# Six buffers for the weighted rows of an expert tile, the expert biases held in SBUF, and other orders of the routing steps

**Profile.** How to read it: one execution, slowest core, us unless ns; L and a number is a source line. 1 busy time by engine, 2 the same in 40 slices (tenths; PEclk the granted TensorE clock), 3 DMA queues, 4 the chain that set the end, 5 groups by cost and what they waited for, 6 DMA issues and landing times.

```text
span 310.3 us, 6136 instructions
## 1 busy us (share of the span) xinstructions
PE 271.9 (88%) x2042; PEld 244.8 (79%) x2042; DVE 112.5 (36%) x357; ACT 91.7 (30%) x281; POOL 107.3 (35%) x119
## 2 busy tenths in 40 slices
PE   8998889995872499999999999999999999999910
PEld 8886767784751398999999999999999998889900
DVE  4799684668476673211111211111111111121100
ACT  3005524634222032332222222333233322222200
POOL 4278834814077675421111111011111111113130
PEclk9999999999695589999999999999999999999975
DMA  7976999999999424799999799989999998872210
GB/s 248 387 203 208 282 313 302 278 321 388 393 391 393 131 87 111 168 347 380 376 361 325 242 308 305 301 241 264 256 292 332 314 293 267 272 239 22 29 20 13
DMA packets 50706, 80.71 MB, mean 260 GB/s; under 512 B 3984, under 2 KB 22688, under 8 KB 50688
## 3 DMA queue, kind: packets, MB, share of 16 engines
q1 hardware_dynamic: 45008, 73.21, 72.3%
q0 software_dynamic: 4736, 6.13, 10.4%
q10 hardware_dynamic: 944, 1.13, 1.1%
HBM read 62.42 MB, written 18.04 MB: 259 GB/s over the span
## 4 chain that ended last, share of the span: by engine, by line
DMA 40%; PE 33%; issue 8%; DVE 6%; POOL 4%; POOLq 2%; SPq 2%; ACT 1%; ACTq 0%; DVEq 0%
DMA out<-space 33%; PE ps L1368 10%; PE ps L1381 9%; DMA space<-in_x_tok 3%; PE ps L1153 2%; PE ps L1163 2%; DMA x_rows<-xa 2%; PE ps L1224 2%; PE ps L1199 2%; POOL x_sorted L345 2%; PE ps L1212 2%; DVE stats L752 1%; POOL rstd L475 1%; DVE kspace L834 1%; DMA space<-x_rows,who_id 1%
## 5 line engine op out<-in xcount | busy, mean ns | idle before, releaser
L555 POOL DMA_INDIRECT out<-space x25 | 38.9, 1555 | 141.1 <-DVE space L1060 78.0
L1368 PEld LDWEIGHTS ps<-space,wslots 128*128 128x128 f32 x544 | 64.5, 195 | 4.2 <-DVE space L1015 2.2
L708 ACT ACTIVATE space<-ps,wslots 128x128 f32<-128x128 f32 x136 | 38.9, 369 | 96.5 <-PE ps L1368 96.5
L1368 PE MATMUL ps<-space,wslots 128*128 128x128 f32 x544 | 65.2, 279 | 2.0 <-DVE space L1015 2.0
L1381 PE MATMUL ps<-wslots,space 128*128 128x256 f32 x272 | 61.5, 379 | 0.0
L1381 PEld LDWEIGHTS ps<-wslots,space 128*128 128x128 f32 x272 | 50.4, 190 | 6.1
L1054 DVE SCALAR_TENSOR_TENSOR eqw<-space,mine 128x4 f32<-128x4 f32 x25 | 5.5, 220 | 76.6 <-DMA out<-space 76.6
L1368 PEld LDWEIGHTS ps<-space,kspace 128*128 128x128 f32 x256 | 29.8, 192 | 1.0 <-DVE space L1015 0.7
L1368 PE MATMUL ps<-space,kspace 128*128 128x128 f32 x256 | 30.0, 275 | 0.3 <-DVE space L1015 0.3
L708 ACT ACTIVATE space<-ps,kspace 128x128 f32<-128x128 f32 x64 | 18.3, 369 | 40.2 <-PE ps L1368 40.2
L1381 PE MATMUL ps<-kspace,space 128*128 128x256 f32 x128 | 29.0, 379 | 0.0
(11 more groups left out here) (157 smaller groups left out, 294.5 us busy)
## 6 DMA issues: line engine op xcount, KB each, us to landing
wslots<-in_w1exp SPq DMA_DIRECT2D x17, 1028.0 KB, 7.4
wslots<-in_w2exp SPq DMA_DIRECT2D x17, 1024.0 KB, 9.9
x_sorted<-blank SPq DMA_DIRECT2D x1, 10600.0 KB, 41.4
kspace<-in_w1exp SPq DMA_DIRECT2D x8, 1028.0 KB, 6.8
kspace<-in_w2exp SPq DMA_DIRECT2D x8, 1024.0 KB, 8.9
space<-x_sorted SPq DMA_DIRECT2D x22, 132.5 KB, 3.7
space<-in_x_dim SPq DMA_DIRECT2D x5, 384.0 KB, 9.1
space<-in_x_tok SPq DMA_DIRECT2D x4, 384.0 KB, 9.1
```

The source lines that it names most:

```text
L555: pool.indirect_dma_start(out=out[:, :], out_offset=bass.IndirectOffsetOnAxis(ap=xg[:, k, AT_TOK:ROW_W].bitcast(u32), axis=0), in_=ysb[:, ...
L708: o = A.activation(hid[:, k % 2, fc, :], ps[:, 2 * (k % 2) + half, f * P:(f + 1) * P], ACT.Gelu, bias=wslot(k)[:, b1_at(fc):b1_at(fc) + 1])
L1368: o = mm(ps[:, 2 * (k % 2) + half, f * P:(f + 1) * P], wslot(k)[:, w1_at(c, fc):w1_at(c, fc) + P], xgT[:, k % 2, c, :], start=(c == 0), st ...
```

**Timings so far.**

- median of three runs: 313.76 us (311.87 to 314.46)
- profiled execution: time, span: 312.15 us, 310.3 us
- busy: TensorE, its weight loads, VectorE, ScalarE, GpSimd: 271.9, 244.8, 112.5, 91.7, 107.3 us
- DMA in the span: 80.71 MB, mean 260 GB/s
- DMA in four slices from 100.8 to 131.9 us: 131, 87, 111, 168 GB/s
- mean granted clock of TensorE: 0.943 of full speed
- largest shares of the chain that ended last: DMA out<-space 33%, PE L1368 10%, PE L1381 9%

**Reference program.**

```python
def reference(x, ...):
    h = tok(x)                        # 16x16 patches -> layernorm(768) -> W, b -> layernorm(256)
    h = h + attn(layernorm(h))        # 16 heads of 16, power-law causal-type mask, softmax, projection
    h = h + ffn(layernorm(h))
    return h

def ffn(x, keys, w1, b1, w2, b2, rw, rb):      # E = 16 experts, TOP_K = 4, F = 1024
    dist2 = jnp.sum((x[:, :, None, :] - keys) ** 2, axis=-1)
    logits = -dist2 + jnp.einsum('bld,ed->ble', x, rw) + rb
    topv, topi = jax.lax.top_k(logits, TOP_K)
    w = jax.nn.softmax(topv, axis=-1)
    hidden = jax.nn.gelu(jnp.einsum('bld,efd->blef', x, w1) + b1, approximate=False)
    exp_out = jnp.einsum('blef,edf->bled', hidden, w2) + b2
    sel = jnp.take_along_axis(exp_out, topi[..., None], axis=2)
    return jnp.sum(w[..., None] * sel, axis=2)
```

**Change tried.** ysb gets six buffers in place of two, one per slot of the ring. The matmuls of the bias (weights_T, bias_rows) and what feeds them go; the 16 bias rows are broadcast to all partitions of SBUF, over the space of Vblk, and VectorE adds the weighted bias row of the tile's expert at the eviction. So h is stored to out as soon as attention is added to it. The sixth weight load waits until x_rows is stored, the notes are stored by ScalarE's queue at the end of routing, and the routing steps choose, normal, positions, take_hT, the expert counts and one group of scatters stand in another order; the logits' shift is computed with a reciprocal on VectorE.

```diff
-        Vblk = sb("Vblk", [P, B, PAIRS, VW])
+        vspace = sb("vspace", [P, B * PAIRS * VW])
+        Vblk = vspace[:, :].rearrange("p (b a n) -> p b a n", b=B, a=PAIRS)
+        b2_rows = vspace[:, 0:E * D]
...
-        ysb = space[:, _o + 2 * D + 2 * F:_o + 4 * D + 2 * F].rearrange("p (k n) -> p k n", k=2)
-        _o += 4 * D + 2 * F
+        ysb = space[:, _o + 2 * D + 2 * F:_o + (2 + RING) * D + 2 * F].rearrange("p (k n) -> p k n", k=RING)
...
             for i in range(RING):
                 if i == RING - 2:
                     sp.wait_ge(s_ps, B)
+                if i == RING - 1:
+                    sp.wait_ge(rows_out, 16 * ROW_TILES)
                 sp.dma_start(w1_runs(i), w1exp[i, :, :, :].rearrange("u p n -> p u n")).then_inc(w1_in[i], 16)
                 sp.dma_start(w2_runs(i), w2exp[i, :, :, :].rearrange("u p n -> p u n")).then_inc(w2_in[i], 16)
-            for t0, t1 in GROUPS:
-                sp.wait_ge(rows_ready, t1)
-                for t in range(t0, t1):
-                    sp.dma_start(x_notes[t * P:t * P + rows_of(t), :], xa[0:rows_of(t), t, D:ROW_W]).then_inc(notes_out, 16)
             for t in range(ROW_TILES):
-                sp.wait_ge(b2_out, t + 1)
+                sp.wait_ge(pr_out, t + 1)
                 sp.dma_start(out[t * P:t * P + rows_of(t), :], h[0:rows_of(t), t, :]).then_inc(out_set, 16)
+            sp.wait_ge(o_ps, B // 2)
+            sp.dma_start(b2_rows, b2.rearrange("e n -> (e n)").partition_broadcast(P)).then_inc(b2_in, 16)
...
-            scatter(pool, 1, (0, 1))
+            scatter(pool, 1, (0,))
             inverse_std(3, *GROUPS[2])
-            scatter(pool, 1, (2, 3))
+            scatter(pool, 1, (1, 2, 3))
...
-                    in_=ysb[:, k % 2, :], in_offset=None, compute_op=ALU.add).then_inc(added, 16)
+                    in_=ysb[:, k, :], in_offset=None, compute_op=ALU.add).then_inc(added, 16)
...
-                    if t == last_attn(t1) + 2:
-                        take_hT(t0, t1)
...
                 o.then_inc(pt_ready, 1)
+                for t0, t1 in GROUPS:
+                    if t == last_attn(t1) + 2:
+                        take_hT(t0, t1)
                 if t + 1 < B // 2:
                     softmax_exp(t + 1)
...
+            act.wait_ge(rows_ready, ROW_TILES)
+            for t in range(ROW_TILES):
+                act.dma_start(x_notes[t * P:t * P + rows_of(t), :], xa[0:rows_of(t), t, D:ROW_W]).then_inc(notes_out, 16)
...
-            def normal(t0, t1):
+            def shift_logits(t0, t1):
                 n = t1 - t0
                 ts = slice(t0, t1)
+                dve.wait_ge(var_ready[3], t1)
+                link(V.tensor_scalar(norm2[:, ts], mv[3][:, ts, 1], EPS, None, ALU.add))
+                link(V.reciprocal(norm2[:, ts], norm2[:, ts]))
+                link(V.tensor_tensor(norm2[:, ts], norm2[:, ts], mv[3][:, ts, 1], ALU.mult))
+                V.scalar_tensor_tensor(out=lbx[:, ts, :], in0=norm2[:, ts, None].broadcast_to([P, n, E]), scalar=-float(D),
+                                       in1=lbias[:, None, :].broadcast_to([P, n, E]), op0=ALU.mult, op1=ALU.add).then_inc(lbx_ready, n)
+
+            def normal(t0, t1):
                 std_known(3, t1)
-                link(V.tensor_tensor(norm2[:, ts], mv[3][:, ts, 1], rstd[3][:, ts], ALU.mult))
-                link(V.tensor_tensor(norm2[:, ts], norm2[:, ts], rstd[3][:, ts], ALU.mult))
-                V.scalar_tensor_tensor(out=lbx[:, ts, :], in0=norm2[:, ts, None].broadcast_to([P, n, E]), scalar=-float(D),
-                                       in1=lbias[:, None, :].broadcast_to([P, n, E]), op0=ALU.mult, op1=ALU.add)
                 for t in range(t0, t1):
                     norm(3, xa[:, t, 0:D], h[:, t, :], t).then_inc(x2_ready, 1)
...
                 dve.wait_ge(lg_ps, t1)
+                dve.wait_ge(lbx_ready, t1)
+                std_known(3, t1)
...
-                    for lag, parts in ((3, (place,)), (2, (normal, choose)), (1, (residual,))):
+                    for lag, parts in ((3, (place,)), (2, (choose, normal)), (1, (residual, shift_logits))):
...
             residual(*GROUPS[2])
             place(*GROUPS[1])
+            shift_logits(*GROUPS[2])
+            choose(*GROUPS[2])
             normal(*GROUPS[2])
-            choose(*GROUPS[2])
             place(*GROUPS[2])
 
...
-            dve.wait_ge(rows_ready, ROW_TILES)
-            e4 = [P, ROW_TILES, TOP_K, E]
-            link(V.tensor_tensor(tmp4[:, :, :, :], hot[:, :, :, :], xa[:, :, AT_W:AT_SLOT, None].broadcast_to(e4), ALU.mult))
-            V.tensor_reduce(Wf[:, :, :], tmp4[:, :, :, :].rearrange("p t k e -> p t e k"), X, ALU.add).then_inc(wf_ready, 1)
...
-            def take_y(i, k, at):
+            def take_y(i, k, at, e):
                 V.scalar_tensor_tensor(out=eqw[:, k % 2, :], in0=xg[:, k, AT_SLOT:AT_TOK], scalar=mine[:, at],
                                        in1=xg[:, k, AT_W:AT_SLOT], op0=ALU.is_equal, op1=ALU.mult).then_inc(dve_step, 1)
-                dve.wait_ge(dve_step, steps[0] + 2 * i + 1)
+                dve.wait_ge(dve_step, steps[0] + 3 * i + 1)
                 V.tensor_reduce(wrow[:, k % 2:k % 2 + 1], eqw[:, k % 2, :], X, ALU.add).then_inc(dve_step, 1)
-                dve.wait_ge(dve_step, steps[0] + 2 * i + 2)
+                dve.wait_ge(dve_step, steps[0] + 3 * i + 2)
+                V.tensor_scalar(b2w[:, k % 2, :], b2_rows[:, e], wrow[:, k % 2:k % 2 + 1], None, ALU.mult).then_inc(dve_step, 1)
+                dve.wait_ge(dve_step, steps[0] + 3 * i + 3)
                 dve.wait_ge(y_ps, i + 1)
-                V.tensor_scalar(ysb[:, k % 2, :], ps[:, 5 + k % 2, 0:D], wrow[:, k % 2:k % 2 + 1], None, ALU.mult).then_inc(y_ready, 1)
+                V.scalar_tensor_tensor(out=ysb[:, k, :], in0=ps[:, 5 + k % 2, 0:D], scalar=wrow[:, k % 2:k % 2 + 1],
+                                       in1=b2w[:, k % 2, :], op0=ALU.mult, op1=ALU.add).then_inc(y_ready, 1)
...
-                if i >= 2:
-                    dve.wait_ge(added, 16 * (i - 1))
-                take_y(i, i, slice(i, i + 1))
                 if i == 0:
-                    dve.wait_ge(b2_ps, ROW_TILES)
-                    for t in range(ROW_TILES):
-                        bank, at = b2_place(t)
-                        V.tensor_tensor(h[:, t, :], h[:, t, :], ps[:, bank, at:at + D], ALU.add).then_inc(b2_out, 1)
+                    dve.wait_ge(b2_in, 16)
+                take_y(i, i, slice(i, i + 1), slice(i * D, (i + 1) * D))
...
-                    dve.wait_ge(added, 16 * (i - 1))
-                    take_y(i, k, bass.ds(i, 1))
+                    dve.wait_ge(added, 16 * (i - (RING - 1)))
+                    e = dve.value_load(tile_ei[0:1, bass.ds(i, 1)], min_val=0, max_val=E - 1)
+                    take_y(i, k, bass.ds(i, 1), bass.ds(e * D, D))
...
-                at_lag(t, 3, positions)
                 at_lag(t, 2, rows2_T)
                 attend(t)
+                at_lag(t, 3, positions)
...
-            pe.wait_ge(pos_read, GROUPS[2][1])
...
-            def weights_T():
-
-                pe.wait_ge(wf_ready, 1)
-                for t in range(ROW_TILES):
-                    o = tr(ps[0:E, 2 + t // 4, (t % 4) * P:(t % 4 + 1) * P], Wf[:, t, :], ident)
-                o.then_inc(wt_ps, 1)
-
-            def bias_rows():
-
-                pe.wait_ge(wt_ready, 1)
-                pe.wait_ge(act_ready, 2)
-                for t in range(ROW_TILES):
-                    bank, at = b2_place(t)
-                    o = mm(ps[:, bank, at:at + D], WT[:, t * P:(t + 1) * P], b2_sb[:, :], start=True, stop=True)
-                o.then_inc(b2_ps, ROW_TILES)
+            mm(ps[:, 6, AT_CNT:AT_CNT + E], ones[:, :], cum[:, ROW_TILES - 1, :], start=True, stop=False)
+            mm(ps[:, 6, AT_CNT:AT_CNT + E], ones[0:LAST_ROWS, :], M[0:LAST_ROWS, ROW_TILES - 1, :], start=False, stop=True).then_inc(cnt_ps, 1)
 
             def tile_T(i, k, n_in, found=False):
 
@@ -1385,15 +1364,10 @@
             tile_T(0, 0, 1, True)
             pe.wait_ge(sel_read, FIRST)
             up(0, 0, 1)
-            weights_T()
             for i in range(RING):
                 nxt = (i + 1) // RING + 1
                 tile_T(i + 1, (i + 1) % RING, nxt, i + 1 < FIRST)
                 down(i, i, 1, i >= 2)
-                if i == 0:
-                    bias_rows()
-                if i == 1:
-                    pe.wait_ge(b2_out, ROW_TILES)
                 up(i + 1, (i + 1) % RING, nxt)
```

More of the change, by code:

```diff
@@ L177, in build @@
         lbias = sb("lbias", [P, E])
-        b2_sb = sb("b2_sb", [E, D])
         ones = sb("ones", [P, P])
@@ L227, in build @@
         es = sb("es", [P, ROW_TILES])
-        Wf = sb("Wf", [P, ROW_TILES, E])
-        WT = sb("WT", [E, PAD_TOK])
         over = sb("over", [P, E, MAX_OVER])
@@ L258, in build @@
         hid = space[:, _o + 2 * D:_o + 2 * D + 2 * F].rearrange("p (k f n) -> p k f n", k=2, f=FCH)
```

(23 more changed lines are left out.)

**Effect.** Change in run time: -1.5%.

The changed kernel takes 309.15 us (median of five, 307.87 to 315.08) beside 313.5 us (311.87 to 314.46) before it: a ratio of 0.985, 95% interval 0.980 to 0.990. Timed again beside the kernel before, on one chip, it was 0.982 (0.973 to 0.991). The trace shown is of an execution at 309.12 us, span 307.3 us, and stands against the one of before at 312.15 us, span 310.3 us.

The account below looks back on a forecast made before the run. The prediction took GpSimd's serial chain of accumulating stores to set the end, with only its start moving: -3.2 us (h), about -1 (weight load), +0.7 (bias rows, notes), about -3.5 of 313.8, giving 310.2 us, range 306.5 to 314.0.

Parts of the forecast that it names:

- The serial store chain keeps its pace: GpSimd's accumulating stores in the expert stage: each waits for the one before, 7.30 us on average, unchanged by six buffers.
- The wait for h goes, 3.2 us: GpSimd, between scatters and first store: its 3.21 us idle until h lands in out disappears, -3.2 us.
- Holding back the sixth weight load, 1 us: Ahead of GpSimd's gathers: x_rows lands sooner, so the 1.88 us wait shrinks by perhaps 1.
- TensorE's saved time is off the path: Expert stage: dropping the bias products, 2.35 us of TensorE, was expected to gain nothing by itself.
- VectorE's extra multiply: Evictions on VectorE: the added work for the bias was expected off the path, costing nothing.
- Bias rows and late notes, +0.7 us: Before the first eviction: 2 MB of broadcast bias rows and notes stored only when all are ready cost +0.7 us.
- The way to be slower that the forecast named: Shared DMA engines, 103 to 122 us: notes or bias land late, first store slips 3 us, to 316.8 us total.

**Why the prediction was right, and where it was right by luck.**

The forecast was 310.2 us, a gain of 3.5; measured were 309.15 us, a gain of 4.35, ratio 0.985 (0.980 to 0.990). The forecast was a sum: 3.2 us from a wait for h that goes, 1 us from holding back a weight load, less 0.7 us for the bias rows and the late notes.

**Main cause.** The gain is the bias taken out of the start of the expert stage. Between TensorE's first tile and GpSimd's second accumulating store the kernel before needs 21.00 us, the changed one 17.94. These 3.06 us are the whole difference of the two traced spans (310.3 and 307.3 us); all the rest nets to +0.06. Two things go together there: h no longer waits for the bias products before it is stored, and TensorE no longer makes them between the first two tiles; no run takes one without the other. With the bias by matmuls put back and all else changed, the kernel took 314.38 us, ratio 0.998 (0.994 to 1.003), and the stretch 21.11 us. Its traced execution is one of its fastest: its span is 1.5 us above that of the changed kernel, since its stores from the second to the last went 1.17 us faster. Four kernels with bias matmuls needed 21.00 to 21.72 us for this stretch; three with bias rows in SBUF, where the rows and not the notes decided, 17.94 to 18.28.

The bias taken out is not enough by itself. In three more traces with bias rows the notes came so late (awaited for 6.20 to 8.82 us) that they held the first store, and the stretch took 19.92 to 23.36 us; one of them is of the kernel with the routing steps in the orders of before and the rest changed, which took 321.29 us. The new orders alone, on the kernel before, gave 0.993 (0.990 to 0.997), so a part of the gain in time may be theirs; their trace does not show it.

**The serial store chain keeps its pace: right.** The forecast took it that each store waits for the one before and that six buffers change nothing. From the second store to the 25th the kernels with two buffers took 170.42 to 172.52 us, those with six 170.21 to 172.23. Only the first gap grew, from 4.15 to 5.59 us, for the reason given below. Six buffers alone, put on the kernel before, gave 0.997 (0.993 to 1.000). With two buffers in the changed kernel the ratio was 0.992 (0.987 to 0.997), beside 0.982 (0.973 to 0.991) with six; its trace loses ahead of the first store, so a small part of the buffers in the time is neither shown nor quite shut out.

**The wait for h goes, 3.2 us: right.** GpSimd's 3.21 us ahead of the first store became 0.30, which is its spacing between issues. With the orders alone changed the wait was 6.88 us, with the bias by matmuls put back into the changed kernel 4.08 us.

**Holding back the sixth weight load, 1 us: right in size, not shown in the time.** GpSimd's wait for x_rows ahead of the gathers fell from 1.88 to 0.70 us. But the gathers then took longer to land (median 6.4 us for 2.9), and TensorE began the first tile only 0.32 us earlier. With the load not held the ratio was 0.988 (0.979 to 0.998), not to be told from the changed kernel.

**"TensorE's saved time is off the path": wrong.** It was off the path only while h held the first store. With h out of the way the second store waits for the second tile's rows: its eviction ends at 124.84 us and it is issued at 125.62. VectorE's extra multiply did stay off the path, as forecast: VectorE stood idle for 2.39 us before that eviction. An estimate from these rows, which no run tests: had TensorE kept the bias work (2.35 us of products in the chain of waits of before, and 0.55 of transposes ahead of them), that eviction would have stayed where it was, starting at 127.31 us, and of the 3.38 us that the second store gained some 0.4 would be left (127.31 + 0.48 + 0.78 = 128.57 for 129.00).

**The orders of the routing steps: not priced at all.** In the changed kernel the scatters come 4.66 us earlier and the first gather 4.82; with the orders alone the gather comes 2.93 us earlier (100.97 us for 103.90), and the held weight load does most of the rest (101.32 us with the load not held, 99.08 with it held). Nearly all of it is given back: from the issue of that gather to the first tile's up it takes 8.60 us in place of 4.10. These are the DMA windows of before, in 5 us each (columns: length, busy us and instructions of TensorE, its weight loads, VectorE, ScalarE and GpSimd, granted clock of TensorE, share of the DMA engines, GB/s):

```profile
100.00:105.00 5.00, 1.84 (x14) 1.57 (x14) 3.24 (x11) 0.00 (x0) 2.71 (x3) 0.50 0.66 213
105.00:110.00 5.00, 3.07 (x16) 2.61 (x17) 3.70 (x14) 0.00 (x0) 3.86 (x4) 0.50 0.41 104
110.00:115.00 5.00, 5.00 (x38) 4.78 (x37) 4.62 (x22) 2.88 (x10) 3.78 (x5) 0.91 0.22 76
```

The same windows after:

```profile
100.00:105.00 5.00, 0.00 (x0) 0.00 (x0) 0.00 (x0) 0.00 (x0) 3.77 (x5) 0.50 0.98 257
105.00:110.00 5.00, 3.00 (x13) 2.63 (x14) 2.68 (x12) 0.00 (x0) 1.14 (x2) 0.50 1.06 387
110.00:115.00 5.00, 5.00 (x33) 4.82 (x33) 2.70 (x13) 2.29 (x8) 3.83 (x4) 0.84 1.07 439
```

The held weight load, h and the 2 MB of bias rows fill the DMA engines (share 0.98 to 1.07) just when the rows of the first tile are gathered; before, their share was 0.66 to 0.22. But the new traffic is not needed for the loss: with the orders alone changed, without any of it, the gather met a share of 0.86 from 100 to 105 us, it took 6.77 us to the first tile's up, and that came only 0.26 us earlier than before. How much each transfer adds is open. Without the new orders the rest of the change was slower than the kernel before, 1.025 (1.018 to 1.033).

**Bias rows and late notes, +0.7 us: too small.** GpSimd waits 3.63 us for the notes, and with the routing steps in the orders of before 8.82. In the changed kernel's trace at 309.12 us this wait does not reach the second store, which waits for its rows on TensorE; where the notes were awaited for 6.20 us and more, they set the first store and with it the second. The rows of DMA issues show why, before and after (issues, KB each, median us to landing):

```profile
x_notes<-xa SPq DMA_DIRECT2D x1, 2.2 KB, 2.6
```

```profile
x_notes<-xa ACTq DMA_DIRECT2D x1, 2.2 KB, 8.5
```

The 2.2 KB of the last row tile take 8.5 us for 2.6. The way to be slower that the forecast named, notes and bias sharing the DMA engines with the held weight load so that the first store slips, is thus real; in the execution at 309.12 us the earlier routing absorbed it, in the traced one at 314.04 us it did not: there the first store left at 125.18 us, later than before (124.85). The Trainium skill, page "DMA: Bandwidth & Descriptors", section "Issuing engines are not separate DMA queues", says that transfers issued from different engines run on the same 16 DMA engines and interleave. The trace agrees: moved from SyncE's to ScalarE's queue the notes still share with the loads, at a DMA share of 0.98 and 1.06 from 100 to 110 us. That the held load alone is to blame did not hold: unheld, the notes were awaited for 1.78 us, the rows for 3.08 in place of 0.70, and the ratio was 0.988 (0.979 to 0.998).

So the place of the gain and the pace of the stores were forecast rightly, and the sum came out right partly by luck: two effects that it left out, 4.82 us of earlier gather and 4.50 us of slower landing, nearly cancel, and the term of h (3.2 us) had about the size of the bias work on TensorE (2.35 and 0.55 us), which took over as the limit.

**What to carry to other kernels.**

When a wait is taken off a serial chain, look at once at what comes second in line: here the chain was released from h and then hung on TensorE's second tile, so work called off the path decided how much of the gain arrived. A load moved into a stretch where the DMA engines idle is not free if a small transfer there is awaited: 2.2 KB took 8.5 us for 2.6. Buffers ahead of a consumer that is serial by itself bought nothing here that stands clear of noise (0.997, 0.993 to 1.000), however often the producer waits for them.

**What the runs showed of the hardware that was not expected.**

TensorE's granted clock in the routing fell in some traces and not in others. The windows from 70 to 80 us, before:

```profile
70.00:75.00 5.00, 2.96 (x48) 2.34 (x45) 4.09 (x12) 1.76 (x5) 3.17 (x4) 1.00 1.05 389
75.00:80.00 5.00, 3.02 (x30) 2.75 (x31) 2.73 (x17) 2.18 (x6) 0.00 (x0) 0.68 1.05 387
```

In the changed kernel's execution at 309.12 us:

```profile
70.00:75.00 5.00, 3.93 (x54) 3.38 (x54) 4.54 (x22) 2.79 (x7) 3.01 (x4) 1.00 1.05 389
75.00:80.00 5.00, 4.28 (x60) 3.71 (x60) 4.49 (x20) 2.26 (x7) 0.15 (x1) 1.00 1.05 387
```

With the orders of before TensorE waits 2.04 us for the copy of the transposed rows, is busy for 2.96 of the 5 us, and the granted clock goes from full (2.4 GHz) to a mean of 0.68 in the next window; 32 small matmuls of attention (L1224) take 1.93 us at 79.23 us and 1.13 at full clock. The clock fell in all three traces of kernels with those orders (0.68, 0.54 and 0.50). With the new orders that wait is gone, and the clock stayed full from 75 to 80 us in four of the seven traces of kernels that have them; in the other three (new orders and bias rows with two buffers; the changed kernel with two buffers; the changed kernel's execution at 314.04 us) it fell to 0.52, 0.50 and 0.50, although TensorE had been busy for 3.90 to 3.92 of the 5 us before, as in the four where it stayed (3.90 to 4.08). Where it fell, the scatters began at 82.12 to 82.25 us, where it stayed, at 80.31 to 81.08. The Trainium skill, page "TensorE: Matmul & The Clock Gate", section "Part 1: The HAM clock gate (the "warmup" mystery)", says that the clock follows how busy TensorE has been. The trace of before agrees in direction; the seven others show that the busy time of this stretch alone does not decide it, and what does is open.

From the end of an eviction on VectorE to the issue of the store that waits for it on GpSimd it took 0.77 to 0.81 us, in the three traces where the first or the second store waited for its rows.
